# Second normalisation of a graph kernel: the node's scale moved from the tile before the weights to the tile behind them

## The diff under test

For the second normalisation, VectorE no longer multiplies the relu by `rstd` before the turn. It applies the relu to the centred tile, which is turned and weighted unscaled; the new `scale_tiles` multiplies the weighted tile by each node's `rstd` while writing it to the first place in `cat`, and ScalarE copies that to the second place. For the row blocks the `scale_tiles` are put at later points of VectorE's order than `norm_last` was. For row block 7 the turn and the product move forward by one and two block parts, for row block 0 likewise; and the cast of the last tally stands behind the tanh of row block 7.

```diff
-            stream((1, LAST - 2, LAST), second(two, True), {2: lambda: h2_turn(LAST)})
-            g2_product(LAST)
+            stream((1, LAST - 2, LAST), second(two, True),
+                   {1: lambda: h2_turn(LAST), 2: lambda: g2_product(LAST)})
             g2_kept(LAST)
...
                         if (row, col) == (6, 1):
-                            between = {3: lambda: h2_turn(0)}
-                        if (row, col) == (7, 1):
-                            between = {1: lambda: g2_product(0)}
+                            between = {1: lambda: h2_turn(0), 3: lambda: g2_product(0)}
...
-                norm_first(NB + q, nodes_of(r))
+                i, src = NB + q, nodes_of(r)
...
+                nc.vector.tensor_tensor(by_tile(centred), src, spread(negmean[:, :]), ALU.add).then_inc(norm_step, 1)
+                dve.wait_ge(norm_step, 6 * i + 3)
+                nc.vector.tensor_scalar(node[:, :], centred[:, :], 0.0, None, ALU.max).then_inc(h_ready, 1)
+                nc.vector.tensor_tensor(by_tile(square), by_tile(centred), by_tile(centred), ALU.mult).then_inc(norm_step, 1)
...
+            def scale_tiles(r):
+
+                q = LAST - r
+                dve.wait_ge(rstd_ready, NB + q + 1)
+                dve.wait_ge(prod_done, 2 * NB + q + 1)
+                nc.vector.tensor_tensor(cat_part(r, 0), by_tile(prod), spread(rstd[:, :]), ALU.mult).then_inc(scaled, 1)
...
             y_and_norm(LAST)
-            norm_last(NB)
+            scale_tiles(LAST)
             count((1, LAST - 2, LAST))
             take_counts(LAST)
             x2_sum(LAST - 1)
             y_and_norm(LAST - 1)
-            norm_last(NB + 1)
             take_counts(LAST - 1)
+            scale_tiles(LAST - 1)
             take_column(LAST, LAST)
...
                     elif i == 0:
                         count((1, row, col), (0,))
                         y_and_norm(r)
-                        count((1, row, col), (1,))
-                        norm_last(NB + LAST - r)
-                        count((1, row, col), (2, 3))
+                        count((1, row, col), (1, 2, 3))
                     elif i == 1:
                         take_counts(r)
                         count((1, row, col))
+                        scale_tiles(r)
...
             for r in range(LAST, -1, -1):
                 q = LAST - r
-                cast_tally(r)
+                if r < LAST:
+                    cast_tally(r)
...
+                if r == LAST:
+                    cast_tally(r)
                 keep_feats(NB + q)
-                act.wait_ge(prod_done, 2 * NB + q + 1)
-                keep_cat(r, 0)
-                keep_cat(r, 2 * F)
+                act.wait_ge(scaled, q + 1)
+                nc.scalar.copy(cat_part(r, 2 * F), cat_part(r, 0)).then_inc(cat_kept, 2)
```

More of the change, by code:

```diff
@@ L184, in gnn_program @@
         y_ready = sem("y_ready")
+        scaled = sem("scaled")
         counted = sem("counted")
@@ L561, in y_and_norm @@
                 dve.wait_ge(y_ready, 2 * q + 2)
-                norm_first(NB + q, nodes_of(r))
+                i, src = NB + q, nodes_of(r)
+                nc.vector.tensor_reduce(total[:, :], src, AX.X, ALU.add).then_inc(norm_step, 1)
+                dve.wait_ge(norm_step, 6 * i + 1)
+                nc.vector.tensor_scalar(negmean[:, :], total[:, :], -1.0 / F, None, ALU.mult).then_inc(norm_step, 1)
+                dve.wait_ge(norm_step, 6 * i + 2)
+                nc.vector.tensor_tensor(by_tile(centred), src, spread(negmean[:, :]), ALU.add).then_inc(norm_step, 1)
+                dve.wait_ge(norm_step, 6 * i + 3)
+                nc.vector.tensor_scalar(node[:, :], centred[:, :], 0.0, None, ALU.max).then_inc(h_ready, 1)
+                nc.vector.tensor_tensor(by_tile(square), by_tile(centred), by_tile(centred), ALU.mult).then_inc(norm_step, 1)
+                dve.wait_ge(norm_step, 6 * i + 4)
+                nc.vector.tensor_reduce(sqsum[:, :], by_tile(square), AX.X, ALU.add).then_inc(norm_step, 1)
+                dve.wait_ge(norm_step, 6 * i + 5)
+                nc.vector.tensor_scalar(var[:, :], sqsum[:, :], 1.0 / F, EPS, ALU.mult, ALU.add).then_inc(norm_step, 1)
+            def scale_tiles(r):
[3 more added lines that the diff above has]
+                nc.vector.tensor_tensor(cat_part(r, 0), by_tile(prod), spread(rstd[:, :]), ALU.mult).then_inc(scaled, 1)
             def take_column(down, col):
@@ L643, in _ @@
             take_column(LAST - 1, LAST - 1)
-            norm_last(NB + 2)
             take_counts(LAST - 2)
             take_column(LAST, LAST - 1)
-            count((1, LAST - 3, LAST - 1))
+            count((1, LAST - 3, LAST - 1), (0, 1))
+            scale_tiles(LAST - 2)
+            count((1, LAST - 3, LAST - 1), (2, 3))
             count((1, LAST - 3, LAST - 2))
@@ L655, in _ @@
                         take_column(2, 2)
-                        norm_last(NB + LAST - 1)
                         take_counts(1)
@@ L659, in _ @@
                         take_column(row, col)
+                        if i == 2:
+                            scale_tiles(1)
                     elif i == 0:
@@ L677, in _ @@
                         take_column(5, 1)
-                        norm_last(NB + LAST)
                         take_counts(0)
@@ L681, in _ @@
                         take_column(row, col)
+                        if row == 6:
+                            scale_tiles(0)
                     else:
```

## The program it belongs to

```python
deg = jnp.maximum((adj != 0).astype(jnp.float32).sum(-1), 1.0) ** (-0.5)
h = jnp.maximum(_layernorm(x), 0.0)
y = h
for k in range(2):
    agg = adj @ y
    y = jnp.tanh(jnp.concatenate([agg, y], axis=1) @ W0[k])
x = x + y
h = jnp.maximum(_layernorm(x), 0.0)               # the second normalisation
x = x + relu((h - deg[:, None] * (adj @ h)) @ W1 + b)
```

## Where the time went without the edit

| | |
|---|---|
| median of 3 runs | 1422.55 us (1422.33 to 1422.88) |
| profiled execution, its own time | 1423.31 us |
| its span in the profile | 1421.4 us |
| TensorE (PE) busy | 1401.4 us, 99% |
| VectorE (DVE) busy | 755.5 us, 53% |
| ScalarE (ACT) busy | 71.0 us, 5% |
| GpSimd (POOL) busy | 40.3 us, 3% |
| DMA | 542.07 MB, mean 381 GB/s |
| granted TensorE clock, mean | 0.999 |

### Its profile

The page is one execution under the profiler, slowest core; times in us unless marked ns, Lnnn a source line. Parts: engine busy times, 40 slices in busy tenths (PEclk is TensorE's granted clock), DMA queues, the critical chain, the costliest instruction groups (busy, mean ns, idle before and its releaser), DMA issues.

```text
span 1421.4 us, 12093 instructions
## 1 busy us (share of the span) xinstructions
PE 1401.4 (99%) x4944; PEld 555.1 (39%) x4944; DVE 755.5 (53%) x755; ACT 71.0 (5%) x118; POOL 40.3 (3%) x25
## 2 busy tenths in 40 slices
PE   6999999999999999999999999999999999999998
PEld 3333333433433343444433444344343333333333
DVE  5322533635925558829934666738357514645234
ACT  2200000000000000000001001000000000000000
POOL 2100000000000000000000000000000000000020
PEclk9999999999999999999999999999999999999999
DMA  9999999999979997957956997989989999999998
GB/s 365 421 421 421 421 421 422 421 420 421 422 305 396 410 376 298 422 226 312 385 215 248 421 393 267 418 337 395 411 336 407 411 421 421 422 421 421 420 421 342
DMA packets 77143, 542.07 MB, mean 381 GB/s; under 512 B 9376, under 2 KB 9632, under 8 KB 11552
## 3 DMA queue, kind: packets, MB, share of 16 engines
q1 hardware_dynamic: 76176, 541.10, 92.9%
q10 hardware_dynamic: 912, 0.20, 0.1%
HBM read 539.16 MB, written 2.10 MB: 381 GB/s over the span
## 4 chain that ended last, share of the span: by engine, by line
PE 94%; DMA 4%; DVE 0%; ACT 0%; issue 0%; POOL 0%; POOLq 0%
PE acc L225 60%; PE side L225 29%; DMA ring<-in_adj 4%; PE prod L283 2%; PE turned L277 1%; PE side L307 1%; PE acc L389 1%; PE acc L316 0%; DMA xres<-in_x 0%; PE side L316 0%; PE prod L292 0%; ACT cat L713 0%; POOL rstd L785 0%; DVE centred L502 0%; DVE act_t L514 0%
## 5 line engine op out<-in xcount | busy, mean ns | idle before, releaser
L225 PE MATMUL acc<-ring,cat 128*128 128x512 f32 (+1 forms) x2752 | 918.8, 596 | 4.7 <-DMA ring<-in_adj 2.8
L528 DVE SCALAR_TENSOR_TENSOR tally<-ring,tally 128x1024 uint8<-128x1024 f32 x504 | 617.3, 1225 | 123.8 <-DMA ring<-in_adj 94.1
L225 PEld LDWEIGHTS acc<-ring,cat 128*128 128x128 f32 (+1 forms) x2752 | 361.5, 165 | 528.6 <-issue 517.8
L225 PE MATMUL side<-ring,cat 128*64 128x512 f32 (+1 forms) x1696 | 423.3, 595 | 0.1
L225 PEld LDWEIGHTS side<-ring,cat 128*64 128x64 f32 (+1 forms) x1696 | 144.2, 144 | 261.3 <-issue 259.5
L573 DVE TENSOR_TENSOR partial<-partial,side 128x512 f32<-128x512 f32 x34 | 23.4, 687 | 153.3 <-PE side L225 153.3
L525 DVE TENSOR_SCALAR tally<-ring 128x1024 uint8<-128x1024 f32 x8 | 5.6, 694 | 118.1 <-DMA ring<-in_adj 118.1
L785 POOL TENSOR_TENSOR rstd<-var,minus_half 128x8 f32<-128x8 f32 x16 | 29.0, 1810 | 1311.6 <-DVE var L508 1311.6
L542 DVE TENSOR_TENSOR pre<-acc,partial 64x512 f32<-64x512 f32 x12 | 8.3, 688 | 78.8 <-PE acc L225 78.6
L551 DVE TENSOR_TENSOR pre<-acc,partial 64x512 f32<-64x512 f32 x14 | 9.6, 689 | 73.8 <-PE acc L225 73.6
L741 ACT ACTIVATE act_t<-pre 128x512 f32<-128x512 f32 x8 | 5.1, 632 | 532.2 <-DVE pre L542 532.2
(11 more groups left out here) (62 smaller groups left out, 180.1 us busy)
## 6 DMA issues: line engine op xcount, KB each, us to landing
ring<-in_adj SPq DMA_DIRECT2D x512, 1024.0 KB, 13.0
xres<-in_x SPq DMA_DIRECT2D x8, 256.0 KB, 16.1
out<-xres SPq DMA_DIRECT2D x7, 256.0 KB, 17.9
out<-xres SPq DMA_DIRECT2D x2, 128.0 KB, 1.7
w<-in_w ACTq DMA_DIRECT2D x6, 16.0 KB, 8.6
w<-in_w ACTq DMA_DIRECT2D x2, 32.0 KB, 7.2
bias<-in_b ACTq DMA_DIRECT2D x1, 32.0 KB, 12.2
```

The costliest lines, as they stand in the source:

```text
L225: return nc.tensor.matmul(out, weights, ring[:, n % RING, s, half * HALF:(half + 1) * HALF], start=start, stop=False, skip_group_check=True)
L528: nc.vector.scalar_tensor_tensor(out=tally[:, row], in0=tile_in, scalar=0.0, in1=tally[:, row], op0=ALU.not_equal, op1=ALU.add).then_inc(c ...
```

## Expected

The prediction took TensorE to bound the second sweep, which the change touches. Its two waits, taken off the starting time, gave 1422.55 - 0.67 - 1.16 = 1420.7 us, range 1419.5 to 1422.2 us.

## On the chip

Change in run time: -0.15%.

| | before | after |
|---|---|---|
| median, 22 runs of each | 1423.08 us | 1420.95 us |
| ratio after / before, 95% interval | | 0.9985 (0.9979 to 0.9991) |
| span of the profiled execution | 1421.4 us | 1418.6 us |
| TensorE busy | 1401.4 us | 1401.3 us |
| VectorE busy | 755.5 us | 757.2 us |

The account below looks back on a forecast made before the run.

Parts of the forecast that it names:

- TensorE bounds the second sweep: Second sweep: TensorE busy 50.00 of 50.00 us from 780 to 830 us; only two waits, 1.2 and 0.7 us, can be won.
- The cast ahead of the tanh: Last tally's cast (1.05 us) ran ahead of the second tanh; putting it behind removes 0.67 us idle before the turn.
- The copies behind the weighted product: Block (5, 7): two copies (1.07 us) stood before the next pass; an earlier product, with 3.4 us streaming behind, wins 1.16 us.
- The turn needs no rstd: Second normalisation: without VectorE's 1.75 us wait for rstd, the turn moves one block part earlier and the product two.
- VectorE waits for the product: Against the gain: VectorE parks for the product before counting, some 4 us in block 7 and more in block 6.
- the ring's lead: Ring slots come free by VectorE's counts; DMA share 0.38 from 760 to 780 us, 0.99 after; lead seems large enough.
- the strongest way to slower: Late counts of both blocks, estimated at 4 us each, starve the ring: 1428 us; chance of slower 0.10.
- The sum: Whole kernel: 1422.55 - 0.67 - 1.16 = 1420.7 us, a gain of 0.13%.

## Review

### Why the prediction was right

The main cause of the 0.15% is that two waits of TensorE in row block 7 of the second sweep are gone: the wait for the tanh cost 0.74 us (measured with the cast alone moved) and the wait for the weighted tile 1.25 us (measured with everything but that move). They went because a cast was put behind the tanh and the weighted product was put ahead of streaming that hides the copying; multiplying the scale behind the weights did not take part in it. From the first tile of the second sweep to the first turn of the output TensorE took 623.93 us before and 621.96 us after.

- **TensorE bounds the second sweep, so only its own waits count.** Right. It had two waits there, 1.2 and 0.7 us, and has none after. Its work in the whole execution did not change (1401.4 and 1401.3 us busy).
- **The cast ahead of the tanh costs 0.67 us.** Right, shown. With the whole change the tanh ends at 751.76 us and TensorE comes to the turn at 752.16 us. With only the cast moved behind the tanh, the turn started with no idle time ahead of it and the stretch took 623.19 us, 0.74 us less. With everything but that move the wait was back at 0.66 us.
- **The copies behind the weighted product cost 1.16 us, and the product, placed earlier, hides them.** Right, shown, and the place is all of it. The estimates of 0.7 us for the scaling and 0.54 us for the copy came out as 0.69 and 0.62 us. With the old normalisation and the product merely put one block part earlier (cast moved too), the stretch took 621.96 us, exactly as with the whole change. With the scale moved behind the weights but the product left behind its pass, the wait was 1.56 us, longer than the 1.16 us before.
- **The turn needs no rstd, and so can go earlier.** The turn doesn't wait for rstd any more, but the gain does not come from that, and the step from the one to the other is not shown. VectorE's eight waits for rstd in the second sweep, 7.6 us in all, are gone, and none of them was on the path: the old normalisation with the product in the earlier place took the same 621.96 us. Even the earlier turn may not have needed it: with only the cast moved, the old relu with its scale ended 7.19 us after the start of the turn of the tanh (752.55 to 759.74 us), and the earlier turn of the whole change came 7.60 us after it (752.16 to 759.76 us). That is an estimate from two traces; no kernel had the old normalisation with the earlier turn.
- **VectorE waits for the product some 4 us before it counts in block 7, and longer in block 6; the ring's lead is large enough.** Right. Its count of the second block began 24.10 us into the stretch (764.09 us) instead of 20.01 us (760.67 us), so 4.1 us late, and it sat idle for 6.24 us ahead of the scaling in block 7 and 9.7 us in block 6. It shows in the loads: over the whole execution the DMA queue's waits that ended with a count of VectorE came to 112.7 us, after 94.6 us before. TensorE did not wait for the ring after 735 us, neither with the change nor in any of the four experiments, so the strongest way to slower, put at 1428 us (two delays of 4 us on 1420.7 us make 1428.7), did not come about.
- **The sum: a gain of 1.83 us, to 1420.7 us.** Measured 1.97 us in the traces, and 2.1 us in the runs, from 1423.08 to 1420.95 us. That the absolute time came out within 0.25 us is in part luck: the three runs that the sum starts from lie 0.53 us under the later median, which makes up for the gain that was put too small. The 0.14 us by which the traces exceed the sum can be read from the rows: matmuls that follow each other without a wait overlap in the profile by 0.07 to 0.08 us (a product of 1.16 us from 762.22 us, the next at 763.30 us), so a wait costs about that much more than the idle time printed with it, 0.74 us for 0.67 us and 1.25 us for 1.16 us. The Trainium skill, "Perfetto Trace Analysis", section "Tensor Engine Instruction (MATMUL, LD_WEIGHTS)", says that the end of a TensorE instruction in a profile is estimated, not observed. Rows whose ends lie 0.07 to 0.08 us behind the next starts are in keeping with that, but no run here shows an observed end; the stretch is taken from starts alone.

These rows show where VectorE's time went, waits of VectorE from 735 to 1365 us (total us, times, longest), first before, then after:

```profile
DVE act_t L514 <- POOL rstd L785: 7.6, 8, 1.8
```

```profile
DVE cat L580 <- PE prod L284: 15.9, 2, 9.7
```

Eight short waits for rstd were exchanged for two long ones for the product. Neither total shows in the time: none of TensorE's waits in the stretch was for VectorE, since it streamed meanwhile. The waits of the DMA queue for VectorE's counts, whole execution (total us, times, longest), first before, then after:

```profile
SPq L801 <- DVE tally L528: 94.6, 31, 9.6
```

```profile
SPq L823 <- DVE tally L527: 112.7, 38, 9.9
```

### What to carry to other kernels

When an engine runs its instructions in their order and a result has to make a round trip through other engines, put the producing step one piece of independent work earlier before rewriting the round trip: here 1.72 us of streaming hid 1.07 us of copies, and the rewritten arithmetic added nothing to the gain, while VectorE had 1.7 us more to do. On an engine that serves the bottleneck, work that nobody waits for (the cast, 1.05 us) goes behind work that is waited for (the tanh). A gain of 0.05% to 0.15% is at or below what the medians resolve; the distance between two starts on the bounding engine, past the part that varies, shows it: here the parts added up to the whole within 0.02 us, in one trace of each kernel.

### What the runs showed that was not expected

- The relu as an operation with one tensor and a constant took 0.43 us for 128 x 512 float32, where the old relu with the scale as a second tensor took 0.69 us, so that relu and scaling apart cost 1.11 us instead of 0.69 us, and not double. An operation with two tensors of that size (`centred`, from `xres` and `negmean`) took 0.69 us too, and one with a constant on 128 x 8 took 0.17 us. The Trainium skill, "VectorE: DVE Perf Modes", section "The perf-mode tier table (the rule you actually need)", gives float32 `tensor_scalar` in SBUF two elements a cycle and `tensor_tensor` one. The rows agree if the 0.17 us of the small operation is taken, as an estimate, for a fixed share: 0.26 us are left of 0.43 us and 0.52 us of 0.69 us.
- In the six traces, what varies without the change lies ahead of the stretch: it began between 739.99 and 741.28 us, a spread of 1.29 us, although no kernel differs in the work ahead of it. TensorE's ring waits there came to between 1.6 and 4.3 us, but not in the order of the starts (4.0 us with a start at 740.50 us, 2.9 us with one at 741.28 us), so that what moves the start is not shown. The kernel with the whole change and the one with the old normalisation in the earlier place meanwhile took the same 621.96 us for the stretch itself.
